# An attention layer with a mixture of experts: the third block of graphs takes the attention form of the first two

**Trace summary.** How to read it: one execution, slowest core, us unless ns; L and a number is a source line. 1 busy time by engine, 2 the same in 40 slices (tenths; PEclk the granted TensorE clock), 3 DMA queues, 4 the chain that set the end, 5 groups by cost and what they waited for, 6 DMA issues and landing times.

```text
span 141.7 us, 3312 instructions; the slowest of 8 cores (140.4 to 141.7 us)
## 1 busy us (share of the span) xinstructions
PE 135.8 (96%) x1055; PEld 132.2 (93%) x1055; DVE 100.6 (71%) x453; ACT 91.9 (65%) x202; POOL 44.5 (31%) x85
## 2 busy tenths in 40 slices
PE   5997998999999999999999999999999999999991
PEld 5886977999999999999999999999999999999991
DVE  1276789899996995889976579976499704683443
ACT  2367999659974999347598728798445386226420
POOL 6304859464802091630370312322201402100000
PEclk9999999999999999999999999999999999999999
DMA  3785993000010000001000000100000200001001
GB/s 105 207 219 107 238 262 101 0 5 0 0 39 0 5 0 0 5 0 45 13 0 2 0 5 0 56 0 7 0 0 0 60 0 0 0 5 58 2 0 37
DMA packets 8969, 5.60 MB, mean 40 GB/s; under 512 B 996, under 2 KB 8440, under 8 KB 8952
## 3 DMA queue, kind: packets, MB, share of 16 engines
q1 hardware_dynamic: 8800, 5.33, 14.3%
q10 hardware_dynamic: 152, 0.07, 0.2%
HBM read 4.34 MB, written 1.05 MB: 38 GB/s over the span
## 4 chain that ended last, share of the span: by engine, by line
PE 81%; ACT 7%; DMA 6%; SPq 2%; issue 1%; DVE 1%; DVEq 0%
PE y_bank L859 40%; PE hid_bank L891 11%; PE hid_bank L897 10%; PE hid_bank L892 10%; DMA W_sb<-L_ffn_W_dram 6%; PE bank_a L1006 2%; PE bank_b L995 2%; PE bank_c L983 2%; PE bank_b L903 2%; ACT W_hi L508 1%; PE bank_a L903 1%; ACT L498 1%; ACT L547 1%; ACT prob L547 1%; DVE acc L632 1%
## 5 line engine op out<-in xcount | busy, mean ns | idle before, releaser
L498 ACT ACTIVATE hid<-hid_bank,b_sb 128x384 f32<-128x384 f32 (+1 forms) x96 | 47.8, 547 | 32.7 <-PE hid_bank L897 32.2
L859 PE MATMUL y_bank<-W_sb,hid 128*128 128x128 f32 x508 | 63.0, 275 | 0.0
L859 PEld LDWEIGHTS y_bank<-W_sb,hid 128*128 128x128 f32 x508 | 60.5, 192 | 0.2 <-issue 0.2
L632 DVE SCALAR_TENSOR_TENSOR acc<-y_bank,gate,acc 128x128 f32<-128x128 f32 x127 | 37.1, 345 | 15.5 <-PE y_bank L859 15.0
L891 PE MATMUL hid_bank<-xn_hi,W_lo 128*128 128x384 f32 (+1 forms) x96 | 33.7, 352 | 0.4 <-ACT hid L498 0.4
L892 PE MATMUL hid_bank<-xn_hi,W_hi 128*128 128x384 f32 (+1 forms) x96 | 30.4, 317 | 0.0
L897 PE MATMUL hid_bank<-xn_lo,W_hi 128*128 128x384 f32 (+1 forms) x96 | 29.5, 317 | 0.0
L891 PEld LDWEIGHTS hid_bank<-xn_hi,W_lo 128*128 128x128 f32 x96 | 18.1, 189 | 1.0 <-ACT hid L498 0.8
L892 PEld LDWEIGHTS hid_bank<-xn_hi,W_hi 128*128 128x128 f32 x96 | 18.2, 189 | 0.0
L897 PEld LDWEIGHTS hid_bank<-xn_lo,W_hi 128*128 128x128 f32 x96 | 17.8, 188 | 0.0
L910 PE MATMUL hid_bank<-ident 128*128 128x128 f32 x82 | 12.2, 295 | 1.6 <-POOL ident L362 1.6
(11 more groups left out here) (134 smaller groups left out, 167.6 us busy)
## 6 DMA issues: line engine op xcount, KB each, us to landing
W_sb<-L_ffn_W_dram SPq DMA_DIRECT2D x4, 256.0 KB, 9.0
x_in<-x_dram SPq DMA_DIRECT2D x4, 192.0 KB, 7.1
adj_in<-adj_dram SPq DMA_DIRECT2D x4, 192.0 KB, 5.3
out_dram<-acc SPq DMA_DIRECT2D x4, 192.0 KB, 2.1
x_in<-x_dram SPq DMA_DIRECT2D x2, 128.0 KB, 3.7
adj_in<-adj_dram SPq DMA_DIRECT2D x2, 128.0 KB, 3.5
out_dram<-acc SPq DMA_DIRECT2D x2, 128.0 KB, 1.8
W_sb<-L_gnn_W_dram ACTq DMA_DIRECT2D x1, 64.0 KB
```

What stands on the lines that cost most here:

```text
L498: a.activation(hid[e % NH][:, h, 0:tokens], hid_bank[m % NHB][:, 0:tokens], ACT.Gelu, bias=b1_sb[:, m:m + 1]).then_inc(act[m], 1)
L632: ins = v.scalar_tensor_tensor(acc[q][:, j, :], y[:, j * D:(j + 1) * D], gate[q][:, j, e:e + 1], acc[q][:, j, :], ALU.mult, ALU.add)
L859: ins = t.matmul(y[:, j * D:(j + 1) * D], hid[e % NH][:, h, cols], W2_sb[:, e * HH + h, :], start=(h == 0), stop=(h == HH - 1))
```

**Timings so far.**

| measure | value |
|---|---|
| median of 3 executions | 143.34 us (143.28 to 155.26) |
| profiled execution, its own time | 143.42 us |
| its span, slowest core | 141.7 us |
| TensorE products, busy | 135.8 us (96%), 1055 instructions |
| VectorE, busy | 100.6 us (71%) |
| ScalarE, busy | 91.9 us (65%) |
| GpSimd, busy | 44.5 us (31%) |
| granted TensorE clock | 1.000 on all cores |

**Computes.**

```python
def gnn(h, adj, W, a, gamma, beta):
    Wh = h @ W
    s1, s2 = Wh @ a[:128, 0], Wh @ a[128:, 0]
    e = s1[:, :, None] + s2[:, None, :]
    e = where(e > 0, e, 0.2 * e)
    e = where(adj > 0, e, -9e15)
    h_prime = softmax(e, axis=2) @ Wh
    return gelu(layernorm(h_prime) * gamma + beta)

def ffn(x, gamma, beta, Wr, br, W1, b1, W2, b2):
    xn = layernorm(x) * gamma + beta
    logits = xn @ Wr + br                      # 8 experts
    w = softmax(the two largest logits)        # 0 for the other six
    return sum(w[e] * (gelu(xn @ W1[e] + b1[e]) @ W2[e] + b2[e]) for e in range(8))

x = x + gnn(layernorm(x), adj, ...)
x = x + ffn(layernorm(x), ...)
```

**Patch.** EARLY_BLOCKS goes from 2 to 3, so block 2 takes the early form: TensorE turns its x into bank_b, ScalarE copies it out and adds the node's own score to the mask, the values are formed ahead of softmax, and VectorE's fused instruction finds the row minimum. GpSimd's products for block 2 (node_prods.2) and VectorE's sum of them go. The turned x of block 2 and its score rows both go through bank_b, with a wait for the gain of block 1 and one for the copy. The loads keep their order. The orders of all engines are new: on ScalarE the roundings of W1 parts 2 and 3 (split_W1_hi.2 and .3) stand behind up.0.0 and up.0.1, and turn_rows ahead of softmax.1; on TensorE project.1 stands behind up.0.0; on VectorE norm_stats.2 stands ahead of both low parts of W1, and gates.0 ahead of project.1. The orders are cut here to the part around the start and the first experts.

```diff
-EARLY_BLOCKS = 2
+EARLY_BLOCKS = 3
...
     "PE": """
-        warm.0 warm.0 warm.0 mix.1 warm.0 warm.0 warm.0 warm.0 warm.0 warm.0 warm.0 warm.0 scores.1
-        turn_rows.0 warm.0 warm.0 warm.0 warm.0 warm.0 warm.0 warm.0 warm.0 warm.0 warm.0 warm.0 warm.0
-        warm.0 warm.0 warm.0 warm.0 warm.0 warm.0 warm.0 ffn_norm.0 warm.0 probT.1 warm.0 warm.0 warm.0
-        warm.0 warm.0 warm.0 logits.0 warm.0 warm.0 warm.0 warm.0 warm.0 project.1 warm.0 up.0.0 up.0.1
-        up.0.2 down.0.0 gatesT.0 up.0.3 bias_term.0 down.0.1 up.0.4 down.0.2 up.0.5 down.0.3 up.0.6
-        scores.2 ffn_norm.1 up.0.7 down.0.4 down.0.5 logits.1 up.1.0 down.0.6 down.0.7 probT.2 up.1.1
-        down.1.0 mix.2 up.1.2 gatesT.1 project.2 down.1.1 bias_term.1 up.1.3 scores.3 up.1.4 up.1.5
...
+        warm.0 warm.0 warm.0 warm.0 warm.0 warm.0 warm.0 warm.0 warm.0 warm.0 scores.1 turn_rows.0
+        warm.0 warm.0 warm.0 warm.0 warm.0 warm.0 warm.0 warm.0 warm.0 warm.0 warm.0 warm.0 warm.0
+        warm.0 warm.0 warm.0 warm.0 warm.0 warm.0 warm.0 ffn_norm.0 warm.0 warm.0 probT.1 warm.0 warm.0
+        warm.0 warm.0 warm.0 warm.0 logits.0 warm.0 warm.0 up.0.0 project.1 up.0.1 down.0.0 up.0.2
+        gatesT.0 down.0.1 node_scores.2 bias_term.0 up.0.3 mix.2 up.0.4 scores.2 up.0.5 down.0.2 up.0.6
+        down.0.3 ffn_norm.1 up.0.7 down.0.4 logits.1 down.0.5 down.0.6 up.1.0 probT.2 down.0.7 up.1.1
+        gatesT.1 project.2 up.1.2 up.1.3 bias_term.1 down.1.0 up.1.4 scores.3 down.1.1 up.1.5 down.1.2
...
     "ACT": """
-        split_W1_hi.1 node_scores.1 affine.0 split_W1_hi.2 scores.1 softmax.1 ffn_norm.0 probT.1 mix.1
-        split_W1_hi.3 turn_rows.0 up.0.0 up.0.1 up.0.2 gatesT.0 affine.1 up.0.3 up.0.4 up.0.5 up.0.6
-        ffn_norm.1 up.0.7 softmax.2 up.1.0 probT.2 up.1.1 mix.2 up.1.2 gatesT.1 up.1.3 up.1.4 up.1.5
-        affine.2 softmax.3 up.1.6 probT.3 ffn_norm.2 up.1.7 mix.3 up.2.0 up.2.1 up.2.2 up.2.3 gatesT.2
...
+        node_scores.1 split_W1_hi.1 affine.0 scores.1 turn_rows.0 softmax.1 ffn_norm.0 mix.1 probT.1
+        up.0.0 split_W1_hi.2 up.0.1 split_W1_hi.3 up.0.2 gatesT.0 node_scores.2 affine.1 up.0.3 up.0.4
+        scores.2 up.0.5 up.0.6 mix.2 ffn_norm.1 up.0.7 softmax.2 up.1.0 probT.2 up.1.1 gatesT.1 up.1.2
+        up.1.3 up.1.4 affine.2 up.1.5 softmax.3 up.1.6 probT.3 mix.3 ffn_norm.2 up.1.7 up.2.0 up.2.1
+        up.2.2 gatesT.2 up.2.3 affine.3 up.2.4 softmax.4 ffn_norm.3 probT.4 up.2.5 mix.4 up.2.6 up.2.7
...
     "DVE": """
-        norm_stats.0 mask.0 node_scores.0 scores.0 norm_stats.1 probT.0 mask.1 project.0 affine.0
-        split_W1_lo.0 node_scores.1 ffn_stats.0 scores.1 ffn_norm.0 mask.2 norm_stats.2 split_W1_lo.1
-        logits.0 probT.1 project.1 gates.0 affine.1 mask.3 bias_term.0 down.0.0 down.0.1 ffn_stats.1
-        down.0.2 node_scores.2 ffn_norm.1 down.0.3 scores.2 down.0.4 norm_stats.3 down.0.5 logits.1
...
+        norm_stats.0 mask.0 node_scores.0 scores.0 probT.0 norm_stats.1 project.0 affine.0 mask.1
+        node_scores.1 ffn_stats.0 scores.1 ffn_norm.0 norm_stats.2 split_W1_lo.0 split_W1_lo.1 logits.0
+        gates.0 probT.1 project.1 mask.2 affine.1 bias_term.0 down.0.0 node_scores.2 norm_stats.3
+        ffn_stats.1 down.0.1 down.0.2 ffn_norm.1 mask.3 scores.2 down.0.3 down.0.4 down.0.5 logits.1
+        gates.1 probT.2 norm_stats.4 down.0.6 node_scores.3 down.0.7 project.2 bias_term.1 affine.2
...
     "POOL": """
-        norm_stats.0 project.0 norm_stats.1 split_b2.0 ffn_stats.0 scale_gamma.0 split_W1_lo.2
-        ffn_norm.0 logits.0 split_W1_lo.3 norm_stats.2 project.1 affine.1 node_prods.2 ffn_stats.1
-        ffn_norm.1 node_prods.3 logits.1 norm_stats.3 project.2 affine.2 node_prods.4 ffn_stats.2
...
+        norm_stats.0 project.0 norm_stats.1 split_b2.0 ffn_stats.0 scale_gamma.0 norm_stats.2 ffn_norm.0
+        logits.0 split_W1_lo.2 project.1 affine.1 split_W1_lo.3 ffn_stats.1 ffn_norm.1 node_prods.3
+        logits.1 norm_stats.3 project.2 norm_stats.4 affine.2 ffn_stats.2 node_prods.4 norm_stats.5
...
@@ -243,8 +242,8 @@
         bank_c = bank("bank_c")
 
         VW = D + 2
-        turn_bank = [bank_b, y_bank[0]]
-        score_bank = [bank_a, y_bank[1]] + [bank_b] * (NB - EARLY_BLOCKS)
+        turn_bank = [bank_b, y_bank[0], bank_b]
+        score_bank = [bank_a, y_bank[1]] + [bank_b] * (NB - 2)
         last_banks = [y_bank[(E - 1) % NYB], bank_b, bank_c]
 
 
@@ -319,14 +318,14 @@
             def load_adj(b):
                 sp.dma_start(adj_in[b][:, :, :], av[:, rows(b), :]).then_inc(adj_loaded[b], 16)
 
-            for b in range(EARLY_BLOCKS):
+            for b in range(2):
                 load_x(b)
                 load_adj(b)
             W1v = W1.rearrange("e k h -> k e h")
             for part in range(W1_PARTS):
                 rows_of = slice(part * (E // W1_PARTS), (part + 1) * (E // W1_PARTS))
                 sp.dma_start(W1_sb[:, rows_of, :], W1v[:, rows_of, :]).then_inc(W1_loaded[part], 16)
-            load_x(EARLY_BLOCKS)
+            load_x(2)
             sp.wait_ge(rows_clear, B1_ROWS_CLEAR)
             sp.dma_start(b1_rows[0:uses, :], b1.rearrange("e (a p) -> (e a) p", p=128)).then_inc(b1_loaded, 16)
             sp.dma_start(b2_rows[:, :], b2.partition_broadcast(128 // E)).then_inc(b2_loaded, 16)
@@ -334,7 +333,7 @@
             sp.dma_start(ffn_beta_sb[:, :], ffn_beta.unsqueeze(1)).then_inc(ffn_loaded, 16)
             sp.dma_start(Wr_sb[:, :], Wr).then_inc(ffn_loaded, 16)
             sp.dma_start(br_sb[:, :], br.partition_broadcast(128)).then_inc(ffn_loaded, 16)
-            load_adj(EARLY_BLOCKS)
+            load_adj(2)
             sp.dma_start(W2_sb[:, :, :], W2.rearrange("e (a p) d -> p (e a) d", p=128)).then_inc(W2_loaded, 16)
 
             def store(b):
@@ -343,7 +342,7 @@
                 q = b % 2
                 sp.dma_start(ov[:, rows(b), :], acc[q][:, 0:BLOCKS[b], :]).then_inc(stored[q], 16)
 
-            for b in range(EARLY_BLOCKS + 1, NB):
+            for b in range(3, NB):
                 load_x(b)
                 load_adj(b)
             for b in range(NB):
@@ -948,12 +947,16 @@
                 if stage == "node_scores":
 
                     pe.wait_ge(x_loaded[b], 16)
+                    if b >= 2:
+                        pe.wait_ge(r_gain, b)
                     transposes(turn_bank[b], [x_in[b][:, j, :] for j in range(n)]).then_inc(a_xT, 1)
                 if stage == "scores":
 
                     pe.wait_ge(a_s12, b + 1)
-                    if b >= EARLY_BLOCKS:
+                    if b >= 2:
                         pe.wait_ge(r_gain, b)
+                    if 2 <= b < EARLY_BLOCKS:
+                        pe.wait_ge(a_xT_sb, b + 1)
                     transposes(score_bank[b], [s12[q][:, 1, j:j + 1].to_broadcast([128, 128])
                                                for j in range(n)]).then_inc(a_score, 1)
                 if stage == "probT":
```

More of the change, by code:

```diff
@@ L47 @@
         warm.0 warm.0 warm.0 warm.0 warm.0 warm.0 warm.0 warm.0 warm.0 warm.0 turn_W.0 node_scores.0
-        centre_W.0 W_a.0 warm.0 warm.0 mix.0 gnn_rows.0 scores.0 node_scores.1 warm.0 warm.0 warm.0
+        centre_W.0 W_a.0 warm.0 warm.0 mix.0 warm.0 warm.0 warm.0 scores.0 node_scores.1 gnn_rows.0
         warm.0 warm.0 warm.0 warm.0 warm.0 warm.0 warm.0 warm.0 warm.0 warm.0 warm.0 warm.0 warm.0
-        probT.0 warm.0 warm.0 warm.0 warm.0 warm.0 project.0 warm.0 warm.0 warm.0 warm.0 warm.0 warm.0
@@ L56 @@
-        scores.2 ffn_norm.1 up.0.7 down.0.4 down.0.5 logits.1 up.1.0 down.0.6 down.0.7 probT.2 up.1.1
-        down.1.0 mix.2 up.1.2 gatesT.1 project.2 down.1.1 bias_term.1 up.1.3 scores.3 up.1.4 up.1.5
-        down.1.2 up.1.6 down.1.3 down.1.4 probT.3 up.1.7 ffn_norm.2 down.1.5 mix.3 logits.2 down.1.6
-        project.3 up.2.0 down.1.7 up.2.1 up.2.2 up.2.3 scores.4 down.2.0 gatesT.2 up.2.4 bias_term.2
-        down.2.1 up.2.5 up.2.6 down.2.2 down.2.3 down.2.4 probT.4 down.2.5 ffn_norm.3 up.2.7 mix.4
@@ L61 @@
[L61 to L65, removed]
@@ L66 @@
-        bias_term.5 down.5.1 up.5.5 down.5.2 up.5.6 down.5.3 down.5.4 down.5.5 up.5.7 down.5.6 down.5.7
+        probT.0 warm.0 warm.0 warm.0 warm.0 warm.0 project.0 warm.0 warm.0 warm.0 warm.0 warm.0 mix.1
+        warm.0 warm.0 warm.0 warm.0 warm.0 warm.0 warm.0 warm.0 warm.0 warm.0 scores.1 turn_rows.0
+        warm.0 warm.0 warm.0 warm.0 warm.0 warm.0 warm.0 warm.0 warm.0 warm.0 warm.0 warm.0 warm.0
+        warm.0 warm.0 warm.0 warm.0 warm.0 warm.0 warm.0 ffn_norm.0 warm.0 warm.0 probT.1 warm.0 warm.0
@@ new lines @@
+        warm.0 warm.0 warm.0 warm.0 logits.0 warm.0 warm.0 up.0.0 project.1 up.0.1 down.0.0 up.0.2
+        gatesT.0 down.0.1 node_scores.2 bias_term.0 up.0.3 mix.2 up.0.4 scores.2 up.0.5 down.0.2 up.0.6
+        down.0.3 ffn_norm.1 up.0.7 down.0.4 logits.1 down.0.5 down.0.6 up.1.0 probT.2 down.0.7 up.1.1
+        gatesT.1 project.2 up.1.2 up.1.3 bias_term.1 down.1.0 up.1.4 scores.3 down.1.1 up.1.5 down.1.2
```

(41 more changed lines are left out.)

**Effect.** The kernel needs nearly the same time, 0.36% less.

The changed kernel takes 142.9 us against 143.4 us, medians of 20 executions each; the ratio is 0.9964 with a 95% interval of 0.9951 to 0.9978, so it is faster by 0.52 us (0.32 to 0.70; the ratio times 143.4 us). The profiled execution spans 141.2 us on its slowest core, 141.7 us before.

The account below looks back on a forecast made before the run. TensorE was taken to bound the kernel from about 24 us to the last products, a stretch beginning with the first GELU. The terms 0.33 - 1.02 = -0.69 us gave 142.6 from 143.34 us, 8 times in 10 between 141.6 and 143.9.

Parts of the forecast that it names:

- the packed stretch would begin 1.02 us earlier: ScalarE's queue ahead of the first GELU: two W1 roundings of 0.51 us each leave the chain, bringing the stretch forward 1.02 us.
- the early form costs TensorE three transposes: Block 2's attention on TensorE: large products keep their number, but turning x adds three transposes, 0.33 us.
- VectorE and GpSimd lie off the path: GpSimd's dropped products, shorter VectorE work and ScalarE's added passes: off the path while nothing waits; no size in the sum.
- Dropping GpSimd's products for block 2: GpSimd's products for block 2: dropping them lies off the path while nothing waits, with no term in the sum.
- The rival: VectorE's block 0 gates delay block 1's gain, so TensorE waits 1.5 to 2 us: 144.2 us; no chance of its own.
- The tail: The kernel's end: claimed unchanged, with no term in the sum.

**Why the prediction was right, and where a term was off.**

The forecast was 142.6 us by a sum of -0.69 us, and 142.9 us (-0.52 us) was measured, in the range and on the forecast side. The range, 141.6 to 143.9, would have held no gain too. The main cause is the one named: two roundings of W1 (it comes in four parts; these are parts 2 and 3) left ScalarE's queue ahead of the first GELU, after which TensorE is packed to the end, and TensorE has the turning of x to do in addition. From VectorE's node scores of block 0 the first GELU came after 14.57 instead of 15.30 us, and from there to TensorE's last product, which is called the packed stretch here, it took 116.16 instead of 115.70 us. With both roundings put back in the changed kernel the gain was gone (ratio to before 1.0019, 0.9989 to 1.0049), and with the early form alone in the old kernel it was slower (1.0043, 1.0006 to 1.008). The sum of the two distances splits the change into its parts: the form alone took it from 131.00 to 131.72 us (+0.72), the changed kernel with both roundings put back has 131.64 (the other orders, -0.08), and the changed kernel 130.73 (the roundings, -0.91). Point by point:

- That the packed stretch would begin 1.02 us earlier, as both roundings of 0.51 us stood on the chain of waits, is the step that was mis-sized: it was 0.73 us. Part 3 gave its full length (15.28 us with both put back, 14.76 with part 2 alone put back). Part 2 gave only 0.19 us (14.76 against 14.57). At its place ScalarE next adds the node scores of block 1, and as these came last, the addition moved by 0.26 instead of 0.51 us. A stretch on the chain is an upper bound for what its removal brings there; the next wait in line says how much of it.
- That the early form costs TensorE three transposes, 0.33 us, and nothing else, was too small: the transposes did take 0.33 us in the chain of after, but the packed stretch grew by 0.46 us. One place where it grew is block 2's product of probabilities and values (project.2), 0.88 us where such products take 0.67. The two together are 0.54 us, so other places gave 0.08 us back; which ones is open. With the form alone in the old orders it grew by 0.72 us.
- That VectorE and GpSimd lie off the path while nothing waits held for the changed kernel, but only because of its orders, and the prediction didn't see why. GpSimd's subtraction, which forms the low part of W1 part 2, can start only after ScalarE's rounding. With the rounding late, it runs from 23.92 us, behind VectorE's gate instructions of block 0 (22.14 to 23.57 us). With that rounding alone put back it ran beside them, held one from 0.17 to 1.24 us, and TensorE's packed stretch grew by 0.72 us: 143.91 us, ratio 1.0061 (1.0026 to 1.0095). The place of part 2 so brings 0.19 us in ScalarE's queue and spares 0.72 us elsewhere: all of the 0.91 us, as with part 2 put back the place of part 3 made no difference (131.64 us either way). The measured gain lies near the forecast partly because this unseen 0.72 us wasn't lost, which is luck.
- Dropping GpSimd's products for block 2 was held to be worth nothing. At the old place nothing here tests it. At the place that the new orders leave free, though, 2.0 us of such products without a reader made the sum of the two distances 2.1 us longer, and the changed kernel took 146.59 us, ratio to before 1.0226 (1.0203 to 1.0248), of which the part over 144.7 us goes mostly with a lower clock on single cores: the 1.81 us that GpSimd idles there are not free to use.
- The rival, that VectorE's gates of block 0 ahead of block 1's gain would delay TensorE's turning of x for block 2, and that the kernel would take 144.2 us, had the right mechanism and the right place. The gain ended at 25.52 us, the early edge of the 25.5 to 26.5 us given, and x was turned from 26.03 us without a wait. The margin was half a microsecond: with the rounding of part 2 put back x waited, for 0.53 us.
- The tail was held to be unchanged. From TensorE's last product to the end of VectorE's last addition it took 0.39 instead of 0.50 us, on every core.
- The terms as measured, -0.73, +0.46 and -0.11 us, give -0.38 us, and -0.52 us was measured (0.32 to 0.70 faster). The 0.14 us between them isn't explained.

One more reading: the early first GELU isn't enough. With the two roundings moved in the kernel before, and GpSimd's subtractions and its products for block 2 moved to match, the first GELU came 0.46 us earlier, but GpSimd's late subtraction held up the statistics of block 1, its activation and with it a later GELU, and also a gate instruction on VectorE (1.22 instead of 0.16 us). The time was 144.58 us, ratio 1.0083 (1.0052 to 1.0113). Which of the other orders heals this wasn't run.

**What to carry to other kernels.**

Work that isn't needed yet is best taken out of the queue of the engine that gates the packed stretch; but price it by what that engine waits for next, not by its own length. When such a step moves, follow what it releases on other engines: here, with part 2's rounding early, a subtraction on GpSimd was released into the short VectorE instructions of the gates. Idle time on GpSimd isn't free where VectorE works on SBUF at the same time, so put its long instructions beside VectorE work that isn't held, as in the kernel before, where such a subtraction (21.97 to 23.25 us) ran beside statistics and a gain that read PSUM, or behind what is urgent.

**What the runs showed of the hardware.**

- A VectorE instruction of 0.17 us took up to 1.25 us when a GpSimd tensor operation was running, and ended within 0.05 us of its end, not slowed in proportion. Others beside the same GpSimd instructions kept their time: the reciprocal at 0.17 us beside the products, and the gain, which reads PSUM, at 0.87 us beside the subtraction. The Trainium skill, page "SBUF — State Buffer", section "Who interferes with whom", states that a VectorE instruction with two SBUF inputs contends with a GpSimd instruction that reads SBUF, that one in a mode that uses both ports contends with GpSimd too, and that "Whoever issues first gets the shared pair for the whole instruction; the other **fully blocks**". The trace agrees: the held ones are a tensor_scalar and tensor_tensor instructions from SBUF to SBUF, each started less than 0.3 us behind a GpSimd instruction and ended with it.
- It seems to go the other way too. GpSimd's rstd_a for block 2, on 3 elements a partition, took 1.22 us at 19.19 us in the changed kernel, while VectorE ran its two subtractions for W1 (19.02 to 20.27 us). In the kernel before the same instruction took 0.85 us at 23.22 us, beside the gain from PSUM. No run moved it alone.
- ScalarE's switch of its function table took 1.28 us, and the first GELU started 0.01 us behind it (21.14 and 22.43 us). The Trainium skill, page "ScalarE: Activation LUTs", section "What ACT_TABLE_LOAD costs", gives about 1283 ns for the load, which the trace confirms, and some 1380 ns of drain on top for a total of about 2.66 us; no such time stands between the load and the GELU here, nor ahead of the load, as ScalarE's copy before it ended at 21.12 us. The measurement decides: the switch cost 1.28 us here.
- TensorE's granted clock fell to 0.50 (1.2 GHz) at the end of a stretch in which it was busy 4.27 of 8 us and stayed there for the next 5 us, in the run that combined the old form with the new orders. From 14 to 50 us of the changed kernel, where it was busy 35.15 of 36 us and waited 0.53 us or less at a time, it stayed at 1.00.
